# Regrouping TensorE's queue in an adaLN transformer layer: score pairs together, gate-up beside project

**Trace summary.** One profiled execution on the slowest core, in us unless ns is written; L12 is line 12 of the kernel. 1 busy time (PEld: TensorE's weight loads), 2 busy tenths in 40 slices (PEclk: granted clock), 3 DMA queues, 4 the chain that ended last, 5 costly groups with the idle time before them and its releaser, 6 DMA issues.

```text
span 439.6 us, 7404 instructions
## 1 busy us (share of the span) xinstructions
PE 401.1 (91%) x2764; PEld 171.4 (39%) x2764; DVE 300.9 (68%) x714; ACT 301.7 (69%) x378; POOL 115.9 (26%) x140
## 2 busy tenths in 40 slices
PE   7999959948999999999999999999999999999883
PEld 7565511101323233343232443432334434348442
DVE  4977489999545765577557665775576658667774
ACT  2445549976997977877979777779797787731440
POOL 3043006080000034143200432431004333400680
PEclk9899979997999999999999999999999999999996
DMA  8934772000000202020300000001000000010001
GB/s 263 348 111 144 236 169 95 0 18 1 19 19 1 54 1 55 0 57 1 97 6 19 2 19 0 19 2 66 1 0 1 1 2 1 1 48 1 1 1 48
DMA packets 17800, 21.24 MB, mean 48 GB/s; under 512 B 2016, under 2 KB 15072, under 8 KB 17760
## 3 DMA queue, kind: packets, MB, share of 16 engines
q1 hardware_dynamic: 16480, 18.62, 14.1%
q0 software_dynamic: 480, 1.57, 1.0%
q10 hardware_dynamic: 800, 0.53, 0.4%
HBM read 13.90 MB, written 6.82 MB: 47 GB/s over the span
## 4 chain that ended last, share of the span: by engine, by line
PE 61%; DVE 21%; ACT 10%; issue 5%; POOL 1%; DMA 1%; DVEq 0%; ACTq 0%; POOLq 0%
PE pv L913 19%; PE scores L900 10%; ACT probs L711 8%; PE ffn L953 7%; PE ffn L967 4%; PE scores L823 4%; DVE w_pos L1494 2%; PE ffn L843 2%; DVE w_neg L1491 2%; PE pv L823 2%; PE scores L1082 2%; DVE pv_squares L1450 1%; DVE w_neg L1218 1%; PE misc L930 1%; PE ffn L930 1%
## 5 line engine op out<-in xcount | busy, mean ns | idle before, releaser
L711 ACT ACTIVATE probs<-scores 128x1024 f32<-128x1024 f32 x235 | 231.4, 1043 | 61.8 <-PE scores L900 61.1
L913 PE MATMUL pv<-probs,v_all 128*32 128x512 f32 x1024 | 138.7, 614 | 7.4 <-DVE pv_squares L1450 7.2
L900 PE MATMUL scores<-q_wide_op,k_wide_op 48*128 48x512 f16 x470 | 89.4, 392 | 9.0 <-issue 4.3
L900 PEld LDWEIGHTS scores<-q_wide_op,k_wide_op 48*128 48x128 f16 x470 | 21.6, 93 | 129.8 <-ACT probs L711 103.3
L953 PE MATMUL ffn<-w_stage,w_gu_t 128*128 128x256 f16 x384 | 50.1, 273 | 6.1 <-DVE w_pos L1494 4.8
L615 POOL TENSOR_TENSOR w_neg<-w_pos 128x256 f32<-128x256 f32 x42 | 27.5, 655 | 93.0 <-DVE w_pos L1494 93.0
L1491 DVE SCALAR_TENSOR_TENSOR w_neg<-w_pos,ffn 128x256 f32<-128x256 f32 x48 | 20.2, 421 | 45.3 <-ACT w_pos L715 45.1
L953 PEld LDWEIGHTS ffn<-w_stage,w_gu_t 128*128 128x128 bf16 x384 | 33.8, 98 | 23.3 <-issue 18.3
L913 PEld LDWEIGHTS pv<-probs,v_all 128*32 128x32 f32 x1024 | 20.6, 109 | 38.9 <-issue 34.3
L1218 DVE TENSOR_TENSOR w_neg<-w_pos,w_neg 128x256 f16<-128x256 f32 x48 | 34.1, 710 | 1.6
L616 POOL TENSOR_TENSOR w_neg<-w_neg 128x256 f32<-128x256 f32 x42 | 33.1, 788 | 3.3
(11 more groups left out here) (218 smaller groups left out, 472.6 us busy)
## 6 DMA issues: line engine op xcount, KB each, us to landing
q_wide_op<-q_scratch SPq DMA_DIRECT2D x32, 96.0 KB, 2.3
k_wide_op<-k_scratch SPq DMA_DIRECT2D x16, 192.0 KB, 3.6
x_sb<-_attn_hidden_states_dram SPq DMA_DIRECT2D x4, 512.0 KB, 8.6
w_stage<-in_L_ffn_w_gate_up_dram SPq DMA_DIRECT2D x2, 1024.0 KB, 13.6
q_scratch<-probs SPq DMA_DIRECT2D x8, 256.0 KB, 2.9
out_dram<-w_stage POOLq DMA_DIRECT2D x6, 256.0 KB, 2.6
w_bf<-in_L_wmod_dram SPq DMA_DIRECT2D x1, 1024.0 KB, 9.1
q_scratch<-probs SPq DMA_DIRECT2D x8, 128.0 KB, 3.0
```

The source lines that it names most:

```text
L711: nc.scalar.activation(probs[:, u % RING, p], scores_bank(i, u, p)[:], ACT.Exp).then_inc(probs_made, 1)
L900: ins = mm(scores_bank(i, u, p)[:, e, :], k_op[rows, 2 * g + p, kt * P:(kt + 1) * P], q_op[rows, i % 2, 2 * g + p, :], start=True, stop=True)
L913: ins = mm(pv_ps[32 * h:32 * h + 32, :], v_all[:, i // 2, g, kt, h // 2, :], probs[:, u % RING, h // 2, h % 2, :], start=(kt == 0), stop=( ...
```

**Starting point.**

| | before |
|---|---|
| median of 3 runs | 442.3 us (442.17 to 442.6) |
| the profiled execution, its own time | 441.36 us |
| span in the profile | 439.6 us |
| PE (TensorE matmul) busy | 401.1 us, 91% |
| ACT (ScalarE) busy | 301.7 us, 69% |
| DVE (VectorE) busy | 300.9 us, 68% |
| POOL (GpSimd) busy | 115.9 us, 26% |
| chain that ended last | PE 61%, DVE 21%, ACT 10%, issue 5% |

**Task.**

```python
mod = (silu(c) @ wmod).reshape(2, 6, 1, 256)
sa, ca, ga, sb, cb, gb = ...            # shifts, scales and gates
h = layernorm(x) * (1 + ca) + sa
q, k, v = heads(h @ wq.T), heads(h @ wk.T), heads(h @ wv.T)
attn = softmax(q @ k.T / sqrt(16))      # per head, 1024 x 1024
x = x + ga * ((attn @ v) @ wo.T)
h = layernorm(x) * (1 + cb) + sb
gate, up = split(h @ ternary_quant(w_gate_up).T)
hn = rms_norm(silu(gate) * up)
x = x + gb * (hn @ ternary_quant(w_proj).T)
```

**Patch.** On TensorE a unit was: scores p=0, gate-up, value products, scores p=1, project. It becomes: scores p=0, scores p=1, value products, gate-up, project. On ScalarE a step's tanh stood between the two exponentials of its unit and now stands behind both. The waits of each operation are the same as before; AT_FFN, LAG, the buffers and the order on VectorE and GpSimd are untouched.

```diff
@@ ScalarE, turn(i, ffn) @@
                         nc.scalar.activation(probs[:, u % RING, p], scores_bank(i, u, p)[:], ACT.Exp).then_inc(probs_made, 1)
-                        if p == 0 and ffn and u in AT_FFN:
-                            s = AT_FFN.index(u)
-                            act.wait_ge(gu_made, (i - 1) * STEPS + s + 1)
-                            nc.scalar.activation(tanh_g[:, s % 2, :], gu_ps[:, 0, :], ACT.Tanh,
-                                                 scale=tanh_scale[:]).then_inc(tanh_made, 1)
+                    if ffn and u in AT_FFN:
+                        s = AT_FFN.index(u)
+                        act.wait_ge(gu_made, (i - 1) * STEPS + s + 1)
+                        nc.scalar.activation(tanh_g[:, s % 2, :], gu_ps[:, 0, :], ACT.Tanh,
+                                             scale=tanh_scale[:]).then_inc(tanh_made, 1)
@@ TensorE, turn(i, ffn, wide) @@
                 for u in range(UNITS):
                     scores(i, u, 0, wide)
-                    if ffn and u in AT_FFN:
-                        gate_up(i, AT_FFN.index(u))
+                    scores(i, u, 1, wide)
                     if u >= LAG:
                         weigh(i, u - LAG)
                     if u < LAG and ffn:
                         weigh(i - 1, UNITS + u - LAG)
-                    scores(i, u, 1, wide)
+                    if ffn and u in AT_FFN:
+                        gate_up(i, AT_FFN.index(u))
                     if ffn:
                         if u in AT_WO:
                             project_attn(i, AT_WO.index(u))
```

**Forecast.** TensorE was taken to bound blocks 1 to 3 where the change acts. Gain 4.4 less loss 3.5 is 0.9 us per block, times three, plus 0.5 in block 0: 3.2 us less, 439.0 us, range 434.0 to 446.0.

**Outcome.** The edit cost 1.7% of the run time.

| | before | after |
|---|---|---|
| median | 442.24 us (4 runs, 441.55 to 442.6) | 449.83 us (4 runs, 448.54 to 450.4) |
| ratio, 95% interval | | 1.0167 (1.0146 to 1.0188) |
| span in the profile | 439.6 us | 446.8 us |
| PE busy | 401.1 us, 91% | 393.9 us, 88% |
| DVE busy, ACT busy | 300.9 us, 301.7 us | 300.5 us, 303.1 us |

The change makes the kernel 1.7% slower. TensorE has less to do, 7 us less of busy time, and takes 7 us longer. VectorE and ScalarE do the same work as before.

What follows compares the result with a forecast made beforehand.

Steps and rivals of the forecast that it cites:

- the sum of the losses: Per block: 2.7 us of waits before project plus 0.8 us at unit 10's value products, 3.5 us lost.
- fewer changes of kind: On TensorE, twelve units per block save 0.21 us each, four with project alone 0.1: 2.9 us gained per block.
- TensorE bounds the full units: In units with gate-up and project, TensorE never idles over 3.16 us; ScalarE needs about 2.4 us and has room.
- Gate-up's waits mostly go: Gate-up moves 1.2 us further from the hidden product; its 4.8 us of waits mostly go, 1.5 us per block.
- Lone projects: In four units per block with project alone, project waits 0.6 us each, one 0.3 longer for the accumulator: 2.7 us.
- The transposition costs 0.8 us, at unit 10 only: At unit 10, value products stand ahead of gate-up and wait for VectorE's transposition: 0.8 us lost per block, an estimate.
- Free units see no change: Units without feed-forward work stay bound by ScalarE's two exponentials; two score pairs ahead of the value products change nothing.
- block 0 gains 0.5 us: Block 0 was given a gain of 0.5 us, added to the net gain of the other three blocks.
- The rival for the slower side: Gate-up beside project saves nothing (1.2 us per block), split values miss project in full units by 0.2: 447 us; slower 0.3.

**Why the prediction was wrong.**

The prediction said 439.0 us, faster by 3.2. The kernel takes 449.83 us where it took 442.24.

**The main cause.** Gate-up was moved behind the value products, 1.2 us later in its unit, and what hangs on it (tanh, four VectorE operations, then project and the transposition) moved with it, while the units without gate-up did not get longer. There TensorE now stands and waits: 10.7 us before project and 4.4 us before value products that need the transposition, 15.1 us where it was 0.8. Three measurements bear this out. With gate-up moved alone the kernel took 455.54 us, 3.1% more than before, with 17.3 us of those waits. With the score pairs brought together alone it took 442.32 us, ratio 1.0009 (0.9988 to 1.0031), without them. And with one VectorE operation on that way shortened by 0.25 us, each of the four units without gate-up in a block got 0.25 us shorter in the new order, and in the old order two of the four did not change at all. This last is read from the traces; the times of the two kernels (446.15 and 439.47 us) moved by 3.7 and 3.0 us and do not separate it. What it would give to take the waits away altogether is not shown: with the last gate-up of each run put early again project's waits went from 10.7 to 1.0 us, but gate-up's own rose from 1.6 to 10.1, and the kernel took 451.72 us.

**The step that failed is the sum of the losses.** The prediction saw the main cause, but put it at 3.5 us per block (2.7 for project, 0.8 for the transposition) and held the other units to be free. Block 2 lost 6.1. Its parts, as differences between the two timelines:

| us per block | predicted | block 2 |
|---|---|---|
| fewer changes of kind on TensorE | 2.9 gained | 2.1 gained |
| gate-up's waits for the hidden product | 1.5 gained | 1.4 gained |
| project's waits | 2.7 lost | 3.4 lost |
| value products' waits for the transposition, units 10 and 26 | 0.8 lost | 1.5 lost |
| wait for ScalarE in unit 10 | nothing | 0.4 lost |
| the units with no gate-up and no project | nothing | 0.8 lost |
| in all | 0.9 gained | 2.6 lost |

The first row is worked out: from the value products of unit 9 to those of unit 30 it was 61.23 us with 1.9 us of waits, and is 63.01 us with 5.8.

**TensorE bounds the full units, and fewer changes of kind save 0.1 us each: right in kind, too large.** A full unit takes 2.95 us where it took 3.16. The score pairs together gave 0.11 (3.06 us in the kernel with that alone), gate-up beside project another 0.1. The Trainium skill, TensorEngine Tiling (Array Packing), section Key Properties, says that a change of tiling mode drains TensorE. The trace fits it: scores use 48 rows, value products 32 columns and both feed-forward products the whole array, and each seam that went gave 0.1 us; that the drain is what costs it is not shown apart. But only eight of the twelve full units gained. In the four that come first behind a unit without project, gate-up waits 0.2 us for the hidden product and project 0.1 us for its split values, and they take 3.28 us or more.

**Gate-up's waits mostly go: right.** They fell from 4.8 to 1.6 us in three blocks, and 0.8 us in which the first gate-up of a block waited for its input went too.

**Lone projects wait 0.6 us each and one 0.3 more, 2.7 us per block: right kind, too small.** The three projects for which the sum held waited 0.65, 1.1 (accumulator) and 0.65 us. The one in unit 25 waited 1.15: VectorE had the RMS norm's small operations ahead of that step, and started it at 200.20 where the tanh had ended at 199.67. The prediction took the way from gate-up to project from a unit in which VectorE was free.

**The transposition costs 0.8 us, at unit 10 only: wrong.** It was looked for at the wrong unit. Unit 10 waits 0.20 us, behind 0.41 us for ScalarE that its second score pair now spends there; with gate-up moved alone, and the pairs apart, it waited 1.11. Unit 26 waits 1.27 us, because in unit 25 VectorE does the late step, then the rest of the norm, then the transposition. In the old order gate-up lay between these value products and the ones before and covered it.

**Free units see no change, and block 0 gains 0.5 us: wrong.** The prediction gave no reason for the 0.5 us, and in its own words saw no change in such units. A second score pair ahead of the value products holds them until the exponential of the unit before is done: TensorE's waits for ScalarE rose from 2.5 to 5.5 us. With the old order put back in the units without feed-forward work and in block 0 alone, a block got 0.57 us shorter, though the kernel as a whole, 449.28 us, did not get clearly faster. Block 0 ended 2.4 us later. About 1.2 us of that goes with the pairs (kernels with the old order in block 0 take 68.5 to 69.0 us for it, kernels with the new one 69.9). The rest goes with TensorE's clock, which after falling within a wait of 6.7 us for a transposition, the same in both, came back to its higher level at about 107.7 us and not at 104.5. The kernel with the old order put back in block 0 has that late return too, so the order is not its cause, and what is stays open.

**The rival for the slower side** said that gate-up and project side by side save nothing (1.2 us per block) and that project misses its split values in full units too, by 0.2 us. It was priced at 447 us. By its own terms, with twelve full units, it adds up to 3.6 us per block and 449.8 us. That this is the measured time is luck. The saving side by side came, 0.1 us each, and split values are late in four full units of twelve, by 0.1 us.

**What to carry to other kernels.**

A reordering that saves seams on the busiest engine also shifts where that engine's results leave for the others. List the edges that come back from them, and measure the room on each in the shortest unit of the schedule, not in the full one: here a full unit gained 0.21 us, and one with project alone, 2.18 us before, came to 2.78 to 4.64. Take the latency of the way back from a unit where the other engines have their side work, and count every edge of the chain: to project, to the next gate-up and to the transposition.

**What the runs showed of the hardware.**

**A VectorE operation with two inputs stood until GpSimd's ended.** In unit 25 of block 1 of the changed kernel the same line of the norm, on 128x2 values, runs twice:

```profile
202.01 0.79 POOL L616 TENSOR_TENSOR w_neg<-w_neg 128x256 f32<-128x256 f32 x1
202.14 0.68 DVE L1179 SCALAR_TENSOR_TENSOR rsq_tmp<-rms 128x2 f32<-128x2 f32 x1
...
203.25 0.16 DVE L1179 SCALAR_TENSOR_TENSOR rsq_tmp<-rms 128x2 f32<-128x2 f32 x1
```

Beside a GpSimd operation it took 0.68 us and ended at 202.82, 0.02 us behind GpSimd's; alone it took 0.16. Blocks 2 and 3 have the same, and so has the kernel before. It stands ahead of the transposition that unit 26 waits for. It also accounts for what cutting the VectorE subtraction of the split from 256 columns to 16 gave, only 0.25 us off 0.72: in unit 17 of block 2 the short one ended at 264.89 and the GpSimd operation beside it at 264.86. The Trainium skill, GPSIMD Engine Reference, section Specifications, says that GpSimd and VectorE share their SBUF interfaces and contend where a VectorE instruction has two SBUF inputs, as these have. The rows agree. What the kernel would gain without this is open, as none was run with the GpSimd operation moved away.

**Short waits took TensorE's clock down, in some blocks and not in others.** With gate-up moved alone TensorE idled 0.93 and 1.49 us within 3.4 us, and its granted clock then fell to 0.56 and 0.58 over 4 us, which is near the lower of its two levels (1.2 of 2.4 GHz); a gate-up there took 1.89 us and not 1.05. This came in two of three blocks. In the whole change waits of 1.15 and 1.27 us at the same place left the clock at 1.00 in the profiled execution, in all three blocks. With the old order put back in the units without feed-forward work, the same two waits were followed by 0.61 and 0.53 over 4 us in one block of three, and value products there took 1.93 us and not 1.07.
